# The router's VectorE steps placed one by one, and the last batch's down products in three single passes, in a two-layer attention and mixture-of-experts kernel

### What does this kernel compute?

```
logits = flat @ router_w.T + router_bias              # 32 experts
scores = softmax(logits)
topk_scores, topk_idx = top_k(scores, 4)
topk_scores = topk_scores / clip(topk_scores.sum(), 1e-12)
h = silu(einsum('nd,ehd->neh', flat, gate_w)) * einsum('nd,ehd->neh', flat, up_w)
expert_out = einsum('neh,edh->ned', h, down_w)
out = (take(expert_out, topk_idx) * topk_scores).sum(axis=1)
out = out + silu(flat @ sgate_w.T) * (flat @ sup_w.T) @ sdown_w.T
```

### What was edited?

The weight scratch and the ring get room for a split (high and low) down weight; nine more pieces are split for it. For the last phase alone (`parted`) ScalarE writes the high part of the hidden product, VectorE the low part, and the down product is three single passes. The ring's load takes six blocks for that phase and five for the others. In all phases VectorE's router steps `route3` and `route4` are taken apart: `max_index` with the cast is a step of its own (`route3i`), and so are the sum over the one-hot entries and what follows it (`route4m`), each with a place in `PLAN`; `route5` is put no earlier than behind them. The planned window of the first layer (`LEN0`) and several planned places of both layers are other numbers, which changes the order of steps on each engine.

```diff
--- before.py
+++ after.py
@@ -48,6 +48,7 @@
 SIL0, SIL1 = 6, 13
 RING = 10
 WBR = 4
+HIR = 4
 SETS = 3
 STACKS = 4
 
@@ -56,7 +57,8 @@
 
 
 PIECE = 4
-PIECES = [(l, m, c) for l in range(2) for c in range(0, CHUNKS[l], PIECE) for m in range(2)]
+PIECES = [(l, m, c) for l in range(2) for c in range(0, CHUNKS[l], PIECE) for m in range(2 + l)]
+PIECES0 = 2 * CHUNKS[0] // PIECE
 
 
 def layer(p):
@@ -96,6 +98,16 @@
 
     p, c = chunk_of(n)
     return routed0(p) + c - SHARED[layer(p)] + 1
+
+
+def parted(p):
+
+    return p == PHASES - 1
+
+
+def parted_chunks(n):
+
+    return max(n - chunk0(PHASES - 1), 0)
 
 
 def quad_buffer(kq):
@@ -121,7 +133,7 @@
     return 0 if i < SIL1 - SIL0 else max(n - SIL1 + 1, NB * CHUNKS[0])
 
 
-LEN0, LEN1, GAP, LENT = 23.28, 34.8, 27.0, 22.0
+LEN0, LEN1, GAP, LENT = 23.98, 34.8, 27.0, 22.0
 
 
 def window(w):
@@ -138,22 +150,24 @@
 PLAN = [{"k": -0.62, "q": -0.474, "set0": 0.24, "set1": 0.332, "set2": 0.424, "set3": 0.498, "set4": 0.601,
          "set5": 0.7, "set6": 0.792, "set7": 0.887, "shift": 0.84, "pv": 3.421, "out": 1.112, "out_tr": 0.647,
          "v": 0.057, "a_tr": 0.2, "proj": 0.3, "mean": 0.433, "var": 0.586, "route": 0.754, "route_exp2": 1.21,
-         "route5": 1.29, "w_tr": 1.4, "gate": 0.01, "gate_step": 0.039, "up": 0.6, "up_step": 0.182,
-         "weigh": 3.0, "down": 2.8, "late": 0.0},
-        {"k": -0.607, "q": -0.5, "set0": -0.4, "set1": -0.285, "set2": -0.17, "set3": -0.033, "set4": 0.075,
-         "set5": 0.185, "set6": 0.3, "set7": 0.415, "shift": 2.7, "ln": 0.493, "ln_step": 0.128, "pv": 4.8,
-         "out": 0.963, "out_tr": 0.9, "v": 0.204, "a_tr": 0.103, "proj": 0.124, "mean": 0.317, "var": 0.5,
-         "route": 0.66, "route5": 0.896, "w_tr": 1.042, "mean0": -3.675, "var0": -3.356, "gate": 0.01,
-         "gate_step": 0.038, "up": 0.356, "up_step": 0.064, "weigh": 1.24, "down": 4.373, "late": 0.0},
+         "route5": 1.29, "w_tr": 1.3092, "gate": 0.01, "gate_step": 0.039, "up": 0.6, "up_step": 0.182,
+         "weigh": 3.0, "down": 2.8, "late": 0.0, "route3": 4.6, "route3i": 4.7, "route4": 6.6, "route4m": 6.7},
+        {"k": -0.6199, "q": -0.5, "set0": -0.4156, "set1": -0.2787, "set2": -0.17, "set3": -0.0306,
+         "set4": 0.075, "set5": 0.185, "set6": 0.3, "set7": 0.415, "shift": 2.7, "ln": 0.493, "ln_step": 0.128,
+         "pv": 4.8, "out": 0.963, "out_tr": 0.9, "v": 0.204, "a_tr": 0.103, "proj": 0.124, "mean": 0.317,
+         "var": 0.4998, "route": 0.66, "route5": 0.8502, "w_tr": 1.0486, "mean0": -3.675, "var0": -3.356,
+         "gate": 0.01, "gate_step": 0.038, "up": 0.356, "up_step": 0.064, "weigh": 1.3581, "down": 4.373,
+         "late": 0.0, "route3": 4.6, "route3i": 4.7, "route4": 8.321, "route4m": 9.242},
         {"score": 0.008, "score_step": 0.134},
         {"gate": 0.252, "gate_step": 0.044, "up": 0.649, "up_step": 0.128, "weigh": 2.271, "down": 2.969,
          "late": 0.0},
-        {"gate": 0.049, "gate_step": 0.111, "up": 0.208, "up_step": 0.112, "weigh": 4.915, "down": 2.809,
-         "late": 0.0},
+        {"gate": 0.049, "gate_step": 0.111, "up": 0.208, "up_step": 0.112, "weigh": 6.0, "down": 5.0,
+         "late": 0.0, "part": 2.6},
         {"k": -0.607, "q": -0.5, "set0": -0.4, "set1": -0.285, "set2": -0.17, "set3": -0.045, "set4": 0.075,
          "set5": 0.185, "set6": 0.3, "set7": 0.415, "shift": 2.7, "ln": 0.493, "ln_step": 0.128, "pv": 4.8,
          "out": 0.963, "out_tr": 0.9, "v": 0.204, "a_tr": 0.103, "proj": 0.124, "mean": 0.317, "var": 0.5,
-         "route": 0.66, "route5": 0.896, "w_tr": 0.981}]
+         "route": 0.66, "route5": 0.896, "w_tr": 0.981, "route3": 4.6, "route3i": 4.7, "route4": 6.6,
+         "route4m": 6.7}]
 
 
 
@@ -220,7 +234,7 @@
         put(t2 + 3 + 2 * k, kind, 0)
 
     for n, (l, m, c) in enumerate(PIECES):
-        t = -50 + 12.0 * n if l == 0 else window(6)[0] + 30.0 * (n - 8)
+        t = -50 + 12.0 * n if l == 0 else window(6)[0] + 20.0 * (n - PIECES0)
         put(t, "piece_load", n)
         put(t + 4, "piece_split", n)
         put(t + 7.5, "piece_store", n)
@@ -298,11 +312,13 @@
             put(a + 1.0, "route1", p)
             put(a + 2.6, "route_exp", p)
             put(a + 3.4, "route2", p)
-            put(a + 4.6, "route3", p)
-            put(a + 6.6, "route4", p)
+            put(a + max(z["route3"], 3.5), "route3", p)
+            put(a + max(z["route3i"], z["route3"]), "route3i", p)
+            put(a + max(z["route4"], z["route3i"], z["route3"]), "route4", p)
+            put(a + max(z["route4m"], z["route4"]), "route4m", p)
             if l == 0:
                 put(w + d * z["route_exp2"], "route_exp2", p)
-            a = w + d * z["route5"]
+            a = max(w + d * z["route5"], a + max(z["route4m"], z["route4"]) + 0.2)
             put(a, "route5", p)
             a = w + d * z["w_tr"]
             put(a, "w_tr", p)
@@ -342,6 +358,9 @@
                 put(up - z["weigh"], "weigh", n)
             put(up, "up", n)
             put(up + 0.9, "hidden", n)
+            if parted(p):
+                put(up + 1.7, "part_hi", n)
+                put(up + z["part"], "part_lo", n)
             put(up + z["down"], "down", n)
         put(up + z["down"] + 1.2, "result", p)
         put(up + z["down"] + 2.0, "store", p)
@@ -368,7 +387,7 @@
                 "shift_tr": ("shift_lo", "shift_hi", "shift_add"), "o_tr": ("heads",), "a_tr": ("a_copy",),
                 "proj": ("add",), "mean0": ("cent0", "sq0"), "var0": ("rstd0", "norm0"), "mean1": ("cent1", "sq1"),
                 "var1": ("rstd1", "norm1", "h_hi", "h_lo"), "route_mm": ("route1",), "w_tr": ("w_copy", "w_store"),
-                "gate": ("silu",), "up": ("hidden", "down")}
+                "gate": ("silu",), "up": ("hidden", "part_hi", "part_lo", "down")}
 
 
 def settle(at):
@@ -382,7 +401,8 @@
         if t < first:
             late = first - t
             for name in (kind,) + SHARED_BANKS[kind]:
-                at[name, n] += late
+                if (name, n) in at:
+                    at[name, n] += late
             todo.append((at[kind, n], kind, n))
         else:
             before = t
@@ -423,11 +443,10 @@
         def sem(name):
             return ctx.enter_context(nc.semaphore(name))
 
-        NCH = chunk0(PHASES)
         w_rows = nc.dram_tensor("w_rows", [PHASES, max(EXPERTS), TOK], F32, kind="Internal").ap()
         x1T = nc.dram_tensor("x1T", [NB, P, TOK], F32, kind="Internal").ap()
 
-        wsc = nc.dram_tensor("wsc", [sum(CHUNKS), P, 5, P], F32, kind="Internal").ap()
+        wsc = nc.dram_tensor("wsc", [sum(CHUNKS), P, 7, P], F32, kind="Internal").ap()
         ffw = [(ffg, ffu, ffd0), (ffg1, ffu1, ffd1)]
 
         ps = ctx.enter_context(nc.psum_tensor("ps", [P, 8, TOK], F32))
@@ -464,7 +483,7 @@
         wt = sb("wt", [32, TOK])
         wbr = sb("wbr", [P, WBR, TOK])
         sil = sb("sil", [P, SIL1, TOK])
-        wl = sb("wl", [P, RING, 5, P], F32R)
+        wl = sb("wl", [P, RING, 6, P], F32R)
 
         pr = sb("pr", [P, PR1, HG, TOK])
         tiles = pr[:, :, :, :].rearrange("p a b c -> p (a b) c")
@@ -480,6 +499,8 @@
 
         qst = sb("qst", [P, STACKS, TOK], F32R)
         kst = sb("kst", [P, STACKS, TOK], F32R)
+
+        hi, lo = qst, kst
         hit = sb("hit", [P, 2, TOK], F32R)
         vx = sb("vx", [P, NT, NH, 32])
         mx = sb("mx", [P, 2, NT, HG])
@@ -510,7 +531,7 @@
                  "st_mm p_r sq_p y_p ln_p ex_p pv o_c o_tr o_rc o_n a_tr a_ev proj xa_in xa1 xa2 "
                  "xn_in mom0 cent0 sqd0 logv0 rstd0 norm0 hr0 aw_in scaled "
                  "mom1 cent1 sqd1 logv1 rstd1 norm1 hr1 hhir hlor rt_mm rt_d rt_e w_c w_tr w_r w_out "
-                 "g_mm sil_r t_r u_mm h_r dn xf x_out").split()
+                 "g_mm sil_r t_r u_mm h_r x_hi x_lo dn xf x_out").split()
         S = {n: sem(n) for n in names}
         px_in = [sem(f"px_in{n}") for n in range(SETS)]
         wl_in = [sem(f"wl_in{n}") for n in range(RING)]
@@ -560,14 +581,14 @@
                 elif kind == "piece_store":
                     l, m, c = PIECES[n]
                     if m == 0:
-                        sp.dma_start(wsc[c + CHUNKS[0] * l:c + CHUNKS[0] * l + PIECE, :, 4, :].rearrange("c p d -> p c d"),
+                        sp.dma_start(wsc[c + CHUNKS[0] * l:c + CHUNKS[0] * l + PIECE, :, 0, :].rearrange("c p d -> p c d"),
                                      ffw[l][2][:, c * P:(c + PIECE) * P].rearrange("p (c d) -> p c d", d=P))\
                             .then_inc(S["down_in"], 16)
                     c += CHUNKS[0] * l
                     wait(sp, "piece_r", n + 1)
                     sp.nop(nofuse=True)
                     for k, part in enumerate((slo, shi)):
-                        sp.dma_start(wsc[c:c + PIECE, :, 2 * m + k, :].rearrange("c p d -> p c d"),
+                        sp.dma_start(wsc[c:c + PIECE, :, 1 + 2 * m + k, :].rearrange("c p d -> p c d"),
```

(45 more changed lines are left out.)

### What did one profiled run look like?

The page is one execution under the profiler, slowest core; times in us unless marked ns, Lnnn a source line. Parts: engine busy times, 40 slices in busy tenths (PEclk is TensorE's granted clock), DMA queues, the critical chain, the costliest instruction groups (busy, mean ns, idle before and its releaser), DMA issues.

```text
span 2246.3 us, 27647 instructions
## 1 busy us (share of the span) xinstructions
PE 1982.6 (88%) x8784; PEld 917.8 (41%) x8784; DVE 1551.6 (69%) x2352; ACT 1631.4 (73%) x1718; POOL 686.3 (31%) x572
## 2 busy tenths in 40 slices
PE   6778989888898887777899998998998998999999
PEld 2223434333343333323344444444444444444456
DVE  5666676676666666767778778777777787786443
ACT  4456666666666664787888888897888888888932
POOL 1203233323333231121333233232331433333335
PEclk8669999999999998889999999999999999999999
DMA  4212243424243332021253443453452643444656
GB/s 133 77 64 73 79 121 93 126 84 126 88 119 109 105 95 61 29 84 34 85 175 117 132 150 119 126 184 91 141 170 80 178 126 118 153 125 137 191 163 205
DMA packets 153486, 262.04 MB, mean 117 GB/s; under 512 B 14912, under 2 KB 48576, under 8 KB 153344
## 3 DMA queue, kind: packets, MB, share of 16 engines
q1 hardware_dynamic: 152048, 259.07, 37.6%
q10 hardware_dynamic: 1296, 1.20, 0.2%
HBM read 241.73 MB, written 21.89 MB: 117 GB/s over the span
## 4 chain that ended last, share of the span: by engine, by line
PE 59%; DVE 19%; ACT 12%; issue 7%; DMA 2%; POOL 1%; DVEq 0%; ACTq 0%; SPq 0%; POOLq 0%
PE ps L915 14%; PE ps L905 8%; DVE mx L1215 7%; PE ps L842 6%; PE ps L813 6%; PE ps L907 6%; PE ps L906 6%; PE ps L781 4%; DVE sil L1299 4%; ACT pr L1011 3%; ACT pr L1017 2%; ACT sil L1079 2%; PE ps L826 2%; DVE pr L1244 1%; ACT pr L1035 1%
## 5 line engine op out<-in xcount | busy, mean ns | idle before, releaser
L1215 DVE TENSOR_REDUCE mx<-ps 128x2 f32<-128x1024 f32 x512 | 625.0, 1222 | 196.4 <-PE ps L813 192.8
L688 POOL TENSOR_TENSOR sil<-sil,wbr 128x512 f32<-128x512 f32 x384 | 485.4, 1285 | 587.4 <-ACT sil L1079 381.6
L905 PE MATMUL ps<-hhi,wl 128*128 128x512 f32 x832 | 488.8, 588 | 46.9 <-DVE kst L1196 19.4
L915 PE MATMUL ps<-sil,wl 128*128 128x512 f32 x832 | 455.7, 630 | 21.4 <-DVE sil L1299 17.5
L1299 DVE TENSOR_TENSOR sil<-sil,ps 128x512 f32<-128x512 f32 x416 | 284.8, 685 | 178.0 <-PE ps L907 169.7
L1009 ACT ACTIVATE pr<-ps 128x1024 f32<-128x1024 f32 x256 | 261.9, 1023 | 179.2 <-PE ps L819 176.0
L1079 ACT ACTIVATE sil<-ps 128x512 f32<-128x512 f32 x416 | 248.0, 598 | 175.9 <-PE ps L907 170.4
L813 PE MATMUL ps<-kst,qst 32*128 32x512 f32 x1024 | 269.6, 521 | 114.6 <-DVE mx L1215 47.3
L907 PE MATMUL ps<-hhi,wl 128*128 128x512 f32 x832 | 332.1, 399 | 0.0
L906 PE MATMUL ps<-hlo,wl 128*128 128x512 f32 x832 | 331.8, 399 | 0.0
L1244 DVE SCALAR_TENSOR_TENSOR pr<-pr,ps 128x1024 f32<-128x1024 f32 x256 | 310.5, 1213 | 30.5 <-ACT pr L1011 30.1
(11 more groups left out here) (163 smaller groups left out, 1675.7 us busy)
## 6 DMA issues: line engine op xcount, KB each, us to landing
wl<-wsc SPq DMA_DIRECT2D x416, 320.0 KB, 3.0
wbr<-w_rows SPq DMA_DIRECT2D x320, 256.0 KB, 3.8
wsc<-sil SPq DMA_DIRECT2D x52, 256.0 KB, 3.4
sil<-in_ffg SPq DMA_DIRECT2D x13, 256.0 KB, 3.2
wsc<-in_ffd SPq DMA_DIRECT2D x13, 256.0 KB, 3.8
sil<-in_ffu SPq DMA_DIRECT2D x13, 256.0 KB, 3.8
pr<-in_xT SPq DMA_DIRECT2D x8, 256.0 KB, 2.7
xa<-in_xT SPq DMA_DIRECT2D x8, 256.0 KB, 3.3
```

The costliest lines, as they stand in the source:

```text
L688: nc.gpsimd.tensor_tensor(v, v, wbr[:, e % WBR, :], ALU.mult).then_inc(S["t_r"], 1)
L905: mm(m, w[0], hhi[:, p % 2, :], start=True, stop=False)
L915: mm(ps[:, B_ACC, :], wl[:, n % RING, 4, :].bitcast(F32), sil[:, sil_slot(n), :], start=(c == 0), stop=(c == CHUNKS[layer(p)] - 1)).then_i ...
L1215: ve.tensor_reduce(mx[:, n // PAIRS % 2, q, j:j + 2], ps[:, score_bank(n):score_bank(n) + 2, :], AX.X, ALU.max).then_inc(S["s_red"], 1)
```

### What were the times without the change?

| | before |
|---|---|
| median time, us | 2243.42 (2237.83 to 2252.44, 3 runs) |
| profiled execution, us | 2248.06 |
| its span, us | 2246.3 |
| granted TensorE clock, mean | 0.954 |
| TensorE busy | 1982.6 us, 88% |
| VectorE busy | 1551.6 us, 69% |
| ScalarE busy | 1631.4 us, 73% |
| GpSimd busy | 686.3 us, 31% |
| chain that ended last | TensorE 59%, VectorE 19%, ScalarE 12%, issue 7%, DMA 2% |

### What was predicted before the run?

TensorE was taken to bound the kernel in the second layer's last batch, where only expert products are left. From 2243.4 us, less 4.7 for that batch and 3 for the router, the forecast was 2236 us, range 2219 to 2249.

### What happened to the run time?

Run time went down by 0.98%.

| | before | after |
|---|---|---|
| median time, us | 2247.55 (2237.83 to 2252.44, 4 runs) | 2223.18 (2220.96 to 2227.79, 4 runs) |
| profiled execution, us | 2248.06 | 2223.83 |
| its span, us | 2246.3 | 2222.0 |
| granted TensorE clock, mean | 0.954 | 0.966 |
| TensorE busy, us | 1982.6 | 1955.4 |

The ratio is 0.9902, with a 95% interval of 0.9877 to 0.9927, about 1%. The medians differ by 24 us, the ratio is worth 22 us. The kernel before spreads widely: 16 more executions of it had a median of 2242.87 us (2236.28 to 2248.99), against which the gain is 20 us. Its profiled execution, 2248.06 us, lies at the upper end of these. In the 16, time and clock go together: a mean granted clock of 0.963 in the two shortest, 0.953 in the longest.

The account below looks back on a forecast made before the run.

Parts of the forecast that it names:

- The router's term: Router's chain on VectorE, 15 times under attention, both layers: split steps and moved places give 0 to -6 us, -3 likeliest.
- The last batch's term: Second layer's last batch: three single passes replace the last product, 36 chunks shrink by 5.6 us, net -4.7 us.
- The end: After the last up product: hidden, copy, subtraction and handovers about 2.2 us, three passes 0.7, so 0.9 us more.
- The room beside TensorE: Last batch: ScalarE and VectorE stay under 1.5 us of a 2.1 us chunk; weight load 309 GB/s, DMA share 0.90.
- The slower side: New program order, first layer's window stretched: TensorE waits about 1 us more in each of 15 attention batches, about 2254 us.

### Why was the prediction right, and where it was not?

**The total.** The forecast was 2236 us, within 2219 to 2249, most likely within 1% of before. The kernel took 2223.18 us, a ratio of 0.9902 (0.9877 to 0.9927), so the time lies in the range, and inside the 1% by 0.0002 only, with an interval that reaches beyond it: that part was luck. Forecast was a gain of 7 us; measured were 20 (against 16 more executions of the kernel before) to 24. The range was wide enough to hold a term that was sized wrongly, the one for the router's steps, and one that was left out, the start. Changed one at a time, the router's place was worth 11 to 12.5 us, the three passes 7 us, and the first layer's planned window 4 us in the kernel before (2 us, not resolved, in the changed one). The other moved places and the quicker pace of the weight pieces were not tested singly.

**The main cause.** The largest part of the gain is one place in VectorE's order. Before, the router's one-hot comparison, its sum and a product (0.89, 0.69 and 0.29 us) stood ahead of a cubic step that TensorE's next score products wait for. TensorE stood still for 3.26 us at such a place, and then the granted clock fell: it was 0.50 from 1715 to 1720 us, right behind such a wait, and below 1.00 in the 4 us behind all six. In the changed kernel the cubic step stands ahead of the comparison, the wait there is 1.3 us, the clock stays at 1.00 in the 4 us behind each of the six, and six phases of the second layer take 911.7 us instead of 924.1. The proof goes both ways. With that place changed in the kernel before, nothing taken apart and TensorE's order untouched, the six phases took 913.7 us and the kernel 2230.4 us against 2242.9. With only that place put back in the changed kernel, the steps still taken apart, the six phases took 924.7 us and the kernel 2234.1 us. VectorE issues in order, so a step that nobody waits for soon holds up one that TensorE waits for. The Trainium skill, "TensorE: Matmul & The Clock Gate", section "Architectural detail: the array is 16× 32×32, not 1× 128×128", states the same: the queues of ScalarE and VectorE are strictly first in, first out. The trace agrees: the cubic step starts at 2026.07 us, right behind the router's three steps from 2024.10 us on.

**The router's term (0 to -6 us, -3 likeliest) failed in its size.** The prediction argued that VectorE's work stays the same and that only a part of TensorE's 21.6 us of waits for cubic steps falls at routers. The first is true. The second is true only in the word: six waits of 3.25 to 3.36 us right behind the router's steps make 19.6 of the 21.6 us. And the sum priced the wait and not what follows it. With the place changed alone the kernel gained 12.5 us, where 3 were forecast. In the window of four phases (the second to the fifth of the six) the kernel with the place changed has TensorE idle for 42.4 us, against 44.1 before, so most of the wait that was removed (2 us at each router) comes back as other waits; but the same 2505 matmuls take 575.45 us instead of 582.56. Four fifths of its 8.8 us are clock. The clock does not fall behind every long wait: in the eight traces of the two kernels and their variants it was below 1.00 in the next 4 us behind 22 of 24 waits of 3.3 us, and behind 5 of 24 of 1.3 us. The two that it spared are in one trace, of the kernel before with only the first layer's planned window changed, which had 575.89 us busy and took 918.3 us for the six phases instead of 924. What decides it in the single case stays open. Without the long waits the four traces lie at 910.6 to 913.7 us, with them at 918.3 to 924.8.

**The last batch's term (-4.7 us) was right in its mechanism, and in its size by two errors that nearly cancel.** The term was 36 chunks, each 0.155 us shorter with three single passes in place of the float32 product, less 0.9 us at the end. Measured from the last residual add to the last result step are 106.3 us before and 101.5 after, -4.8 us; with one float32 down product put back in the changed kernel the stretch took 105.9 us. A chunk fell from 2.24 to 2.04 us, by 0.20 us and not 0.155: the nine passes take 0.227 us each (2.04 / 9), less than the 0.235 that was used, where the kernel before already showed 0.23 ((2.24 - 0.86) / 6). That makes an estimated 7.2 us over 36 chunks instead of 5.6. Of the float32 product the Trainium skill says, in "FP8 and Floating Point Precision", section "TensorE Precision Notes", that true FP32 takes four passes through the array; the trace comes near it, since 0.86 us is 3.8 times 0.227 us. The end cost more than the forecast 0.9 us. From the end of the last up product to the last result step it was 2.0 us before (2241.00 to 2243.01) and is 3.9 us now (2214.91 to 2218.78), 1.9 us more. The forecast had the hidden product, copy, subtraction and passes of the last chunk in a row; it had not seen that the last hidden product first waits 0.7 us (2214.91 to 2215.65) behind the low part of the chunk before. The two together would give 5.3 us; the other 0.5 us are not taken apart. The last rows of the changed kernel, on TensorE and VectorE, show it:

```profile
2215.04 0.69 DVE L1340 TENSOR_TENSOR kst<-sil,qst 128x512 fp32r<-128x512 f32 x1 [0.70 <-ACT qst L1116]
...
2215.65 0.68 DVE L1336 TENSOR_TENSOR sil<-sil,ps 128x512 f32<-128x512 f32 x1
...
2217.77 0.50 PE L943 MATMUL ps<-qst,wl 128*128 128x512 f32 x1 [1.02 <-DVE kst L1340]
```

**The room beside TensorE was judged right.** Forecast were a weight and row traffic of 309 GB/s at a DMA share of 0.90; measured are 316 to 324 GB/s at 0.89 to 0.92, with TensorE busy for 20.00 of 20 us. ScalarE and VectorE take 11.3 and 13.4 us in 20, so 1.2 and 1.4 us of a chunk, under the 1.5 us forecast.

**The start was missing from the sum.** The prediction looked at the first layer's stretched window only as a danger. The window moves, among other steps, the second group's key and query products ahead of a score step in the first 50 us. With that number alone changed the kernel before took 2238.9 us against 2242.9 (ratio 0.9983, 0.997 to 0.9997), and its first residual add began at 158.4 us instead of 166.5. With it put back in the changed kernel, the add began at 168.2 us, but the time of 2225.4 us is not clearly different from 2223.2. In all eight traces the order at the start and the clock go together: from 45 to 50 us the granted clock was 0.50 in the four with the old order and 0.83 to 1.00 in the four with the new. So the start is worth 4 us in the timed runs of the kernel before and 8 to 9 us in the two pairs of traces that differ in this number alone; how much of that is order by itself and how much the later fall of the clock was not settled.

**The slower side did not come.** The danger named was 1 us more of waiting in each attention batch. From the first to the eighth residual add, seven batches of the first layer, it took 739.3 us against 739.7, with nine more weight pieces split beside it, and the next two batches 306.9 us against 306.4.

### What carries over to other kernels?

Where two engines take turns, look in the order of the in-order engine for steps without a near reader that stand ahead of one that TensorE waits for. List the single waits and not only their total: here six of twelve made 19.6 of 21.6 us, all at the same place in the order. When TensorE is nearly full, price a wait of some microseconds with the clock behind it, from windows of busy time at the same number of matmuls: here 7.1 us of clock to 1.7 us of idle time. Taking a step apart gave nothing here by itself; the place alone gave the gain.

### What was not expected of the hardware?

- The same waits drew different clocks. Behind waits of TensorE of 3.3 us the granted clock fell in 22 of 24 cases, and behind waits of 1.3 us, in phases with otherwise much the same work, in 5 of 24. One kernel with the long waits in its second layer had matmuls busy for 575.89 us in four phases where the other traces with them had 582.56 to 583.85. With one order of steps at the start, the first residual add still came anywhere from 162.9 to 168.2 us in four traces. The Trainium skill, "TensorE: Matmul & The Clock Gate", section "What's actually happening", says that the block that sets the clock watches TensorE's activity on a rhythm of its own that does not start anew with a kernel, which fits differences from run to run; no run here shows that block itself.
- The spread of one kernel goes with its clock: in 16 executions of the kernel before, the two shortest (2236.3 and 2236.4 us) had a mean clock of 0.963 and the longest (2249.0 us) one of 0.953.
- Where single passes follow each other without a gap at full clock, nine of them took 2.04 us, 0.227 us each.
